# A two-layer graph network: edge rows for maxima in chunks of 16 instead of 8, and gathers of layer two without a bound

**Profile.** The page is one execution under the profiler, slowest core; times in us unless marked ns, Lnnn a source line. Parts: engine busy times, 40 slices in busy tenths (PEclk is TensorE's granted clock), DMA queues, the critical chain, the costliest instruction groups (busy, mean ns, idle before and its releaser), DMA issues.

```text
span 3141.2 us, 39011 instructions
## 1 busy us (share of the span) xinstructions
PE 2122.2 (68%) x12518; PEld 1333.5 (42%) x12518; DVE 1295.7 (41%) x2408; ACT 415.7 (13%) x1081; POOL 2353.9 (75%) x2221
## 2 busy tenths in 40 slices
PE   0488898898987566665666666666665666666664
PEld 0478788887876222232222222222322222222222
DVE  6677767777765022233222233222223222233223
ACT  4133332333321000000000000000000000000000
POOL 7777777777773777777777777777777777777773
PEclk9899999999998788888888888887889888888887
DMA  7566766666673333333333333333333333333332
GB/s 224 182 204 206 224 208 206 216 206 221 207 223 92 104 106 105 106 106 106 106 106 102 106 106 107 106 105 105 105 105 105 106 106 102 104 107 106 106 106 49
DMA packets 241502, 424.97 MB, mean 135 GB/s; under 512 B 77516, under 2 KB 172383, under 8 KB 241468
## 3 DMA queue, kind: packets, MB, share of 16 engines
q0 software_dynamic: 109760, 302.51, 33.5%
q1 hardware_dynamic: 117596, 109.21, 11.1%
q10 hardware_dynamic: 14112, 12.85, 1.2%
HBM read 480.05 MB, written 12.87 MB: 157 GB/s over the span
## 4 chain that ended last, share of the span: by engine, by line
POOL 54%; issue 19%; PE 11%; DMA 8%; DVE 5%; POOLq 1%; DVEq 1%; ACT 1%; SPq 0%; ACTq 0%
POOL arena L558 44%; POOL arena L544 8%; DMA arena<-x_d,src_t 4%; PE segB L700 2%; PE segA L700 2%; PE hidA L635 2%; DMA arena<-attr_in,ell_idx 2%; DMA dst_t<-dst_s_in 2%; DVE arena L1121 1%; PE hidB L635 1%; PE zb L667 1%; POOL onehot L515 1%; POOLq L500 1%; DMA aggT<-dst_split_in,aggT 1%; DVE aggT L997 1%
## 5 line engine op out<-in xcount | busy, mean ns | idle before, releaser
L558 POOL DMA_INDIRECT arena<-x_d,src_t x1568 | 1614.4, 1030 | 522.9 <-issue 458.1
L700 PE MATMUL segB<-arena,onehot 128*32 128x256 f32 x1568 | 524.1, 495 | 394.8 <-DMA arena<-x_d,src_t 394.0
L700 PE MATMUL segA<-arena,onehot 128*32 128x256 f32 x1568 | 473.2, 456 | 366.1 <-DMA arena<-x_d,src_t 365.8
L544 POOL DMA_INDIRECT arena<-attr_in,ell_idx x392 | 550.6, 1405 | 151.1 <-issue 109.4
L700 PEld LDWEIGHTS segB<-arena,onehot 128*32 128x32 f32 x1568 | 197.1, 136 | 684.7 <-DMA arena<-x_d,src_t 383.7
L700 PEld LDWEIGHTS segA<-arena,onehot 128*32 128x32 f32 x1568 | 182.1, 126 | 627.1 <-DMA arena<-x_d,src_t 434.5
L1197 DVE TENSOR_TENSOR x2b<-zb,arena 128x256 f32<-128x256 f32 x49 | 20.8, 424 | 802.3 <-PE zb L741 802.3
L798 ACT ACTIVATE std<-mv,eps_col 128x1 f32<-128x1 f32 x196 | 57.7, 295 | 1505.4 <-DVE mv L1152 1505.3
L1121 DVE TENSOR_TENSOR arena<-arena 128x3072 f32<-128x3072 f32 x98 | 250.8, 2559 | 7.3
L667 PE MATMUL zb<-w0b,hT 128*128 128x256 f32 x784 | 180.1, 383 | 7.8 <-ACT hT L830 7.8
L1186 DVE TENSOR_TENSOR z<-hidA,arena 128x512 f32<-128x512 f32 x49 | 33.9, 691 | 318.8 <-PE hidA L727 318.8
(11 more groups left out here) (155 smaller groups left out, 2878.5 us busy)
## 6 DMA issues: line engine op xcount, KB each, us to landing
arena<-attr_in SPq DMA_DIRECT2D x98, 768.0 KB, 4.8
arena<-x_d,src_t POOLq DMA_INDIRECT x1568, 2.8
arena<-attr_in,ell_idx POOLq DMA_INDIRECT x392
xT_b<-xT_in SPq DMA_DIRECT2D x49, 128.0 KB
xn_b<-x_in SPq DMA_DIRECT2D x49, 128.0 KB
x_d<-out_b ACTq DMA_DIRECT2D x49, 128.0 KB
xn_b<-x_d SPq DMA_DIRECT2D x49, 128.0 KB, 2.3
y_out_d<-out_b ACTq DMA_DIRECT2D x49, 128.0 KB, 1.8
```

Of the source, the lines that this page charges most:

```text
L544: pool.indirect_dma_start(ell[s.par][:, j * CHUNK * EF:(j + 1) * CHUNK * EF], None, t["attr"], bass.IndirectOffsetOnAxis(ap=ell_idx[s.par] ...
L558: pool.indirect_dma_start(gath[g][:, c, :], None, x1_d, bass.IndirectOffsetOnAxis(ap=src_t[s.par][:, g * COLS + c:g * COLS + c + 1], axis= ...
L700: mm = pe.matmul(seg[half][q * WIN:(q + 1) * WIN, 0:D], onehot[s.par][:, g * COLS + c, :], gath[g][:, c, :], start=(c == 0), stop=(c == CO ...
```

**Old kernel.**

- Time, median of 3 (lowest, highest): 3143.28 us (3142.29, 3147.06)
- The profiled execution: time, span: 3143.11 us, 3141.2 us
- Mean granted clock of TensorE: 0.862 of full speed
- Busy: TensorE, its weight loads, VectorE, ScalarE, GpSimd: 68%, 42%, 41%, 13%, 75%
- Chain that ended last, by engine: GpSimd 54%, issue 19%, TensorE 11%, DMA 8%, VectorE 5%
- First and last gather of layer two: 1001.9 us, 3092.8 us
- Indirect gathers: layer one (L544), layer two (L558): 392, 1568
- Issue to landing of a gather of layer two, median: 2.8 us

**Reference program.**

```python
# layer one
out1 = segment_sum(edge_attr, col, n)
cnt  = segment_sum(ones, col, n)
out2 = where(cnt > 0, segment_max(edge_attr, col, n), 0)
out3 = out1 / maximum(cnt, 1.0)
h = concatenate([x, out1, out2, out3, u[batch]], axis=1)
h = relu(h @ W1 + b1) @ W2 + b2
x = layernorm(x + (h + x))
# layer two
agg = segment_sum(x[src] * edge_weight[:, None], dst, n)
h = agg + epsilon * x
h = relu(layer_norm(h @ w1.T + b1, g1, beta1))
h = relu(layer_norm(h @ w2.T + b2, g2, beta2))
x = layernorm(x + h)
```

**Modification.** The rows for the maxima come in 4 chunks of 16 a node and not in 8 of 8; the sum of 64 rows at most stays. VectorE halves each chunk three times in the long form and not twice, masks a tail of 16 rows, and joins 4 chunks and not 8. A scratch table of the setup, twice as long, moves to another tile. In layer two the gathers have no `bounds_check`; the register that held it is still kept. TensorE takes the four groups of a half together: it waits for the gathers of all four, goes through the four column groups in turn, and gives back four buffers at once. The matmuls of the node block now stand before and between the halves.

```diff
-CHUNK = 8
-FULL = 7
+CHUNK = 16
+FULL = 3
...
-                    last_row = wait_for_bound(msg_ps, (s.i - 1) * GROUPS + g + 1, NP - 1)
+                    wait_for_bound(msg_ps, (s.i - 1) * GROUPS + g + 1, NP - 1)
                     for c in range(COLS):
                         pool.indirect_dma_start(gath[g][:, c, :], None, x1_d,
                                                 bass.IndirectOffsetOnAxis(
-                                                    ap=src_t[s.par][:, g * COLS + c:g * COLS + c + 1], axis=0),
-                                                bounds_check=last_row, oob_is_err=False
+                                                    ap=src_t[s.par][:, g * COLS + c:g * COLS + c + 1], axis=0)
                                                 ).then_inc(gath_in[g], 16)
...
-            def messages(s, g):
-                half, q = g // 4, g % 4
-                if q == 0:
-                    wait(pe, msg_copied, s.i * 2 - 1 + half)
-                pe.wait_ge(gath_in[g], s.i * 16 * COLS + 16 * COLS)
+            def messages(s, half):
+                wait(pe, msg_copied, s.i * 2 - 1 + half)
+                for g in range(half * 4, half * 4 + 4):
+                    pe.wait_ge(gath_in[g], s.i * 16 * COLS + 16 * COLS)
                 for c in range(COLS):
-                    mm = pe.matmul(seg[half][q * WIN:(q + 1) * WIN, 0:D], onehot[s.par][:, g * COLS + c, :],
-                                   gath[g][:, c, :], start=(c == 0), stop=(c == COLS - 1))
-                mm.then_inc(msg_ps, 1)
+                    for q in range(4):
+                        g = half * 4 + q
+                        mm = pe.matmul(seg[half][q * WIN:(q + 1) * WIN, 0:D], onehot[s.par][:, g * COLS + c, :],
+                                       gath[g][:, c, :], start=(c == 0), stop=(c == COLS - 1))
+                mm.then_inc(msg_ps, 4)
...
-                for g in range(GROUPS):
-                    messages(s, g)
-                    if g == 0 and m is not None:
-                        turn_x1(m)
-                    if g == 1 and m is not None:
-                        first1(m)
-                    if g == 3 and m is not None:
-                        turn_h1(m)
-                    if g == 5 and m is not None:
-                        second1(m)
+                if m is not None:
+                    turn_x1(m)
+                    first1(m)
+                messages(s, 0)
+                if m is not None:
+                    turn_h1(m)
+                    second1(m)
+                messages(s, 1)
                 turn_messages(s)
...
-                for left in (CHUNK // 2, CHUNK // 4):
+                for left in (CHUNK // 2, CHUNK // 4, CHUNK // 8):
                     tt(rows[:, :, 0:left * EF], rows[:, :, 0:left * EF], rows[:, :, left * EF:2 * left * EF], ALU.max)
                     settle()
...
-                for left in (4, 2):
-                    tt(chunk_max[:, 0:left, :], chunk_max[:, 0:left, :], chunk_max[:, left:2 * left, :], ALU.max)
-                    settle()
+                tt(chunk_max[:, 0:2, :], chunk_max[:, 0:2, :], chunk_max[:, 2:4, :], ALU.max)
+                settle()
```

More of the change, by code:

```diff
@@ L236, in build @@
         iota_i = early(WIDE, dt=I32)
-        eights_i = early(CHUNK, dt=I32)
-        eights_f = early(CHUNK)
+        chunks_i = early(CHUNK, dt=I32)
+        chunks_f = early(CHUNK)
         limit_i = early(BLOCKS - 1, 1, I32)
@@ L263, in build @@
         full_f = early(BLOCKS * FULL).rearrange("p (b j) -> p b j", j=FULL)
+        by_slot = early(BLOCKS * CHUNK).rearrange("p (b j) -> p b j", j=CHUNK)
         flat, room, taken[0] = z1, HID1, 0
         skipped = early(BLOCKS * FULL).rearrange("p (b j) -> p b j", j=FULL)
-        flat, room, taken[0] = chunk_max[:, :, :].rearrange("p j f -> p (j f)"), (FULL + 1) * EF, 0
-        by_slot = early(BLOCKS * CHUNK).rearrange("p (b j) -> p b j", j=CHUNK)
         taken[0] = 0
@@ L478, in _ @@
             pool.iota(iota_i, pattern=[[1, WIDE]], base=0, channel_multiplier=0).then_inc(consts_ready, 1)
-            pool.iota(eights_i, pattern=[[CHUNK, CHUNK]], base=0, channel_multiplier=0).then_inc(consts_ready, 1)
+            pool.iota(chunks_i, pattern=[[CHUNK, CHUNK]], base=0, channel_multiplier=0).then_inc(consts_ready, 1)
             pool.iota(limit_i, pattern=[[STEP, BLOCKS - 1]], base=2 * STEP, channel_multiplier=0).then_inc(consts_ready, 1)
@@ L971, in window_check @@
                 dve.wait_ge(consts_ready, 4)
-                dve.tensor_copy(eights_f, eights_i)
+                dve.tensor_copy(chunks_f, chunks_i)
                 dve.tensor_copy(limit_f, limit_i)
@@ L1027, in _ @@
             tt(full_f, deg.unsqueeze(2).to_broadcast([P, BLOCKS, FULL]),
-               eights_f[:, 1:CHUNK].unsqueeze(1).to_broadcast([P, BLOCKS, FULL]), ALU.is_gt)
+               chunks_f[:, 1:FULL + 1].unsqueeze(1).to_broadcast([P, BLOCKS, FULL]), ALU.is_gt)
             ts(rinv[:, :], deg, 1.0, None, ALU.max)
@@ L1038, in _ @@
             tt(idx_f[:, :, 0:FULL], start[:, 0:BLOCKS].unsqueeze(2).to_broadcast([P, BLOCKS, FULL]),
-               eights_f[:, 0:FULL].unsqueeze(1).to_broadcast([P, BLOCKS, FULL]), ALU.add)
+               chunks_f[:, 0:FULL].unsqueeze(1).to_broadcast([P, BLOCKS, FULL]), ALU.add)
             ts(skipped, full_f, -SKIP, SKIP, ALU.mult, ALU.add)
@@ L1056, in _ @@
             ts(full_cap[:, :, :], full_f, 0.5, 2.0, ALU.subtract, ALU.mult)
-            ts(eights_f, eights_f, 1.0 / CHUNK, None, ALU.mult)
+            ts(chunks_f, chunks_f, 1.0 / CHUNK, None, ALU.mult)
             settle()
@@ L1060, in _ @@
             tt(by_slot, idx_f[:, :, FULL:FULL + 1].to_broadcast([P, BLOCKS, CHUNK]),
-               eights_f.unsqueeze(1).to_broadcast([P, BLOCKS, CHUNK]), ALU.add)
+               chunks_f.unsqueeze(1).to_broadcast([P, BLOCKS, CHUNK]), ALU.add)
             settle()
```

**After the run.** Faster: a run takes 5.0% less time than it did.

The changed kernel takes 2988.3 us (median of 4 runs, 2987.97 to 2989.26) against 3145.17 us before (median of 4 runs by now): a ratio of 0.950, 95% interval 0.948 to 0.952, so 157 us less. Forecast were 3076 us, 67 us less.

What follows compares the result with a forecast made beforehand. GpSimd's gather issue was taken to set or share the pace in both layers, with TensorE next in layer one. 3143 - 49 (layer one) - 20 (layer two's bound) + 2 (last step) gave about 3076 us, range 2985 to 3125.

Steps and rivals of the forecast that it cites:

- Layer two was sized at 18 us: Layer two: 20 us saved on 1,568 gathers without the bound, against a last step that may end 2 us later.
- layer one at 49: Layer one: a step falls from about 17.5 to 16.5 us, over 49 steps 49 us saved.
- 1 to 2% of a gather's 1.01 us: Layer two's gathers: the bound's comparison costs this share, 20 us in all, perhaps nothing or several times that.
- The products round the column groups: Layer two: TensorE is left more idle, off the path; grouping four buffer releases costs nothing.
- GpSimd's issues pace layer one: Layer one: eight gathers took 13.6 us a step; four of twice the size take at least 4 x 1.3 us off.
- 17.5 us a step: Layer one: the pace assumed for the kernel before the change.
- the 16.5 forecast: Layer one: the step time in us expected after the change, with TensorE as limit and some gain lost to transfers.
- TensorE at about 16 us: Layer one: once GpSimd has slack, TensorE limits the step at this time.
- VectorE's halvings grow while its last steps shrink: Layer one's maxima: halvings, 2.56 us each before, get longer and the last ones shorter; no net size given.
- the transfers' load: Layer one: one issue stretched to 2.99 us and a 0.86 us VectorE wait show a load taking part of the gain.
- a slower kernel, 3187 us: Rival: transfers hold layer one, costing 0.9 us more a step, and layer two gains nothing; chance of slower 0.06.
- the 0.2 MB more a step: Layer one: rounding edges up to multiples of 16 adds this to the 3.7 MB moved at 209 GB/s.

**Why the prediction was wrong.**

**The direction was right and the size was not.** The time fell by 157 us where 67 were forecast. Layer two was sized at 18 us and gave 85; layer one at 49 and gave 68. The time lies just inside the range of 2985 to 3125 us, whose lower end allowed for a bound that costs several times the guess.

**The main cause: what a bound costs in a gather.** The forecast saw that layer two is 1,568 gathers of GpSimd end to end, so that only their own cost can shorten it. It put the bound at 1 to 2% of a gather's 1.01 us, 20 us in all, and said itself that no row of the trace had a gather without one. That step failed. The median went from 1.009 to 0.957 us, 5%, and the 0.30 us between two gathers stayed. The mean went from 1.030 to 0.975 us, in all 1614.4 to 1529.2 us: 85 us. With the bound alone taken out of the kernel before, it took 3053.8 us against 3146.8, 93 less; with the bound alone put back into the changed kernel, 3072.6 against 2988.3, 84 more. That the gathers pace the layer was right. The size was a guess per instruction, multiplied by 1,568; 0.01 us of error in it is 16 us.

**The products round the column groups.** They were said to lie off the path, and they do, but for 7 us at most. TensorE's products went from 524.1 + 473.2 to 168.6 + 167.9 us busy. With the chunks alone changed the kernel took 3079.5 us, with the chunks and the products 3072.6. Without a bound no such gain is seen: a gather took 973 ns on average with the old order of the products and 975 with the new. The Trainium skill ("TensorEngine Tiling (Array Packing)", Theoretical Speedup) gives up to 4 times where one dimension is 32 or less. The trace has 997.3 against 336.5 us, about 3 times. Such a gain is worth next to nothing here, beside an engine that works end to end.

**Layer one: the right mechanism, a wrong pace, a wrong next limit.** The forecast let GpSimd's issues pace layer one, and this held. With each chunk of 16 rows fetched by two gathers of 8, same bytes and same VectorE work, the kernel took 3096.5 us and not 2988.3, and GpSimd was occupied for 398 of 400 us. But the pace before was taken as 17.5 us a step; it was 18.03 (865.4 us over 48 steps). It went to 16.43, near the 16.5 forecast. That nearness is luck, since neither of the two things that the 16.5 were made of, TensorE and the load of the transfers, held the layer. 48 x 1.60 = 77 us, less 11 because the end of the layer now trails the last gather by 57.0 us and not 46.4, plus 1.5 from an earlier start, make the 68 measured.

The engine named as the next limit, TensorE at about 16 us, was the wrong one. It was VectorE. TensorE was busy for 178.57 / 200 x 18.03 = 16.1 us a step before, at a granted clock of 0.93, and for 186.47 / 200 x 16.43 = 15.3 now, at 0.97. Per step VectorE's busy time went from 142.14 / 200 x 18.03 = 12.8 us to 169.61 / 200 x 16.43 = 13.9, and with the pauses in which it lets its own last operation finish it has no slack. Leaving out its mask of 1.75 us took 81 us off the time; only then was TensorE busy for 200 of 200 us. The forecast had VectorE's halvings grow while its last steps shrink, and this nearly held: by the medians of its operations the maxima took 9.07 us a step before and take 9.46 now, 0.4 of the 1.1 us. The larger part is VectorE being held up. Its last maximum has a median of 259 ns before and after, but from 130 to 850 us its mean is 739 ns now and was 260. Of 51 VectorE operations of layer one that ran over 0.15 us longer than their shortest, 46 were running when GpSimd's operation for the one-hot tables ended.

**The transfers.** The forecast read an issue of 2.99 us and a short wait for landing as the transfers' load, let that load eat a part of the gain, and built its way to a slower kernel, 3187 us, upon the 0.2 MB more a step. This was a misreading. With no edge rows fetched for the maxima at all, the kernel before kept its time (3145.7 against 3143.1 us) and the mean issue stayed at 1.397 us, while the transfers fell from 209 to 112 GB/s. And the changed kernel's 236 GB/s rose to 266 when VectorE's mask was left out. The long issues have another mark: in every kernel here, each of layer one's gathers over 1.1 us ends 0.86 to 0.92 us behind the end of a VectorE operation, 121 of 121 before and 64 of 64 after. The Trainium skill ("SBUF — State Buffer", SBUF: two separate sides) says that GpSimd and VectorE take turns at a shared pair of ports, each for a whole instruction, if the VectorE operation has two inputs in that memory and the GpSimd operation reads it, or if VectorE runs in a two-port mode. Only for the latter does it say that a transfer issued from GpSimd is starved. The trace agrees on the turns, and goes further: float32 operations with two inputs, as the halvings are, held up gathers for up to 3.2 us (4.19 us for one that takes 1.005 at least). With two gathers a chunk a gather took 1.498 us against 1.405 before, 36 us over 392 of them. By the VectorE operation that each long gather ends behind, those behind the mask, now twice as large, lost 44 us and not 10, those behind the operation that follows the halvings 17, where none stood before, and those behind the halvings 127 and not 137. That VectorE holds them up is read from these traces; no run isolates it.

**What to carry to other kernels.**

- Where one engine issues the same instruction end to end, every option of that instruction is a cost times its count. Measure one with and one without before sizing a change; here 0.052 us in the median was 5% of the instruction, and the kernel was 84 and 93 us faster without it.
- A gather on GpSimd cost by the instruction here, not by its bytes: half as many of twice the size took half the time (272.7 against 550.6 us), though more rows were fetched. Before blaming the transfers for a long issue, lay it beside VectorE's operations in the timeline.
- When the pacing engine is relieved, add up the busy time and the pauses of each other engine for the new code, to find the one that is next, and add what its neighbour will hold it up. Taking 1.75 us a step off that engine here made a step 1.46 us shorter.

**What the runs showed of the hardware.**

- A gather of layer two (128 rows) without a bound took 0.952 us at least and with one 1.005, for a bound in a register. It isn't the register: with a constant bound the gathers of layer one took 1.005 us at least as well. The 0.30 us between two gathers was the same in all kernels. Nor is it the row: with 16 rows a node in place of 8 a gather took 0.997 us at least and not 1.005.
- The holding up goes both ways. VectorE's last maximum, 0.26 us in most steps, took 1.85 us when GpSimd's one-hot operation ran, in the changed kernel:

```profile
620.97 1.91 POOL L514 TENSOR_TENSOR onehot<-dloc,iota_f 128x1024 f32<-128x1024 f32 x1 [0.23 <-POOL dloc L507]
621.14 1.85 DVE L1126 TENSOR_TENSOR max_w<-chunk_max 128x96 f32<-128x96 f32 x1
```

  It ended 0.11 us behind GpSimd's operation. This is not so in every step, but by the means of 739 and 260 ns it costs this one operation 0.5 us a step, and VectorE paces the layer now.
- TensorE with less to do was granted less clock: in layer two 0.83 of full speed on average from 1100 to 2800 us before, with 1084.60 us busy, and 0.71 after, with 540.20. Full speed is the 2.4 GHz level, and such a mean lies between it and 1.2 GHz. It cost nothing there: with the bound in both kernels, a gather took 1.009 us in the median at 0.84 and at 0.68.
